# Placing the dense pairs at the borders of a graph kernel's walks

### What does this kernel compute?

```
# third layer: six steps over the edges
for _ in range(6):
    agg = segment_sum(x[row], col); message = relu((agg / deg) @ W_h.T + b)
    x = x + message
# fourth layer: one graph convolution, and a dense product
h = tanh(gcn_conv(x, edge_index, W1, b1))
return h @ W2 + b2
```

### What was edited?

The list of slots is built differently. Ahead of walk 0 there is still one lone pair; ahead of each of walks 1 to 5 there are two. The last slot of walks 0 to 4 holds its two iterations alone. Walk 5 keeps its four pairs, and four pairs are left for the last hop in place of five. The work is the same, in another order: 11 lone pairs instead of 5, 30 pairs in the slots of walks 0 to 4 instead of 35.

```diff
-    ALONE3, LAST_PAIRS = STEPS - 1, IT // 2 - 3
+    LONE, LAST_PAIRS = 2, IT // 2 - 3
     for w in range(STEPS):
-        if w < ALONE3:
+
+        for _ in range(LONE if w else 1):
             slots.append(Slot3(left.popleft(), ()))
         for i in range(0, IT, 2):
-            with_pair = w < STEPS - 1 or i // 2 < LAST_PAIRS
+            with_pair = i < IT - 2 if w < STEPS - 1 else i // 2 < LAST_PAIRS
             slots.append(Slot3(left.popleft() if with_pair else None, (w * IT + i, w * IT + i + 1)))
```

### Where does the old version spend its time?

How to read it: one execution, slowest core, us unless ns; L and a number is a source line. 1 busy time by engine, 2 the same in 40 slices (tenths; PEclk the granted TensorE clock), 3 DMA queues, 4 the chain that set the end, 5 groups by cost and what they waited for, 6 DMA issues and landing times. The chain is left out here.

```text
span 3403.8 us, 47154 instructions
## 1 busy us (share of the span) xinstructions
PE 2600.9 (76%) x11513; PEld 1637.8 (48%) x11513; DVE 2210.1 (65%) x8375; ACT 2003.6 (59%) x4380; POOL 1431.0 (42%) x1505
## 2 busy tenths in 40 slices
PE   5878777787777799999983667888888887775740
PEld 2555444555555544444442224565656555553520
DVE  6656777788977633333335548888888887876630
ACT  2779777767786545555546556666666665543510
POOL 6576665464426400000000006464646464544466
PEclk8899888989788999999995668899999998766875
DMA  4767554555656533333338555454545444333211
GB/s 96 200 194 210 159 149 135 174 165 165 198 170 184 165 120 135 136 136 136 136 114 244 199 199 159 151 165 145 159 149 157 153 153 141 103 99 101 93 57 41
DMA packets 528606, 505.66 MB, mean 149 GB/s; under 512 B 57710, under 2 KB 389589, under 8 KB 528250
## 3 DMA queue, kind: packets, MB, share of 16 engines
q1 hardware_dynamic: 477166, 416.41, 38.2%
q0 software_dynamic: 47184, 85.73, 9.3%
q10 hardware_dynamic: 4028, 0.99, 0.1%
HBM read 247.20 MB, written 260.19 MB: 149 GB/s over the span
## 5 line engine op out<-in xcount | busy, mean ns | idle before, releaser
L1760 POOL DMA_INDIRECT h_G<-step_tab,row_i x294 | 290.2, 987 | 498.7 <-DMA step_tab<-l_NR 254.8
L1760 POOL DMA_INDIRECT h_M<-step_tab,row_i x294 | 280.5, 954 | 199.3 <-PE h_P L1864 100.7
L789 PE MATMUL a_PA<-a_H,w 128*128 128x512 f32 x504 | 277.0, 680 | 91.1 <-ACT a_H L946 87.8
L1509 DVE TENSOR_SCALAR b_Y<-b_BP,col 128x512 f32<-128x512 f32 x148 | 111.1, 751 | 350.8 <-PE b_BP L1463 350.8
L208 ACT ACTIVATE l_ln_sd<-l_ln_mv,lneps 128x8 f32<-128x8 f32 (+1 forms) x136 | 41.0, 302 | 427.3 <-DVE l_ln_mv L2066 378.3
L1463 PE MATMUL b_BP<-b_Z,w 128*128 128x512 f32 x592 | 266.3, 592 | 0.0
L1491 ACT ACTIVATE b_Z<-b_BQ,bn 128x512 f32<-128x512 f32 x148 | 115.0, 777 | 256.8 <-PE b_BQ L1455 256.6
L2102 DVE TENSOR_TENSOR_SCAN h_T<-keep,h_T,h_P 128x512 f32<-128x512 bf16 x196 | 223.4, 1140 | 49.8 <-PE h_P L1864 36.5
L1551 POOL TENSOR_TENSOR b_d<-b_d,neghalf 128x1 f32<-128x1 f32 x1 | 0.6, 572 | 591.7 <-DVE b_d L1542 591.7
L270 POOL DMA_INDIRECT h_G<-msg_tab,row_i x147 | 141.6, 964 | 216.5 <-issue 108.6
L239 ACT ACTIVATE a_HI<-a_X,a_ln_nm,a_ln_rs 128x128 f32<-128x128 f32 x490 | 201.1, 484 | 22.5 <-DVE a_ln_nm L222 22.5
(11 more groups left out here) (355 smaller groups left out, 6706.2 us busy)
## 6 DMA issues: line engine op xcount, KB each, us to landing
b_HI<-hin_tab SPq DMA_DIRECT2D x148, 256.0 KB, 2.7
y_tab<-b_Y SPq DMA_DIRECT2D x148, 256.0 KB, 2.0
l_Y<-y_tab SPq DMA_DIRECT2D x148, 256.0 KB, 3.5
l_X<-x_tab SPq DMA_DIRECT2D x148, 256.0 KB, 4.2
x_tab<-a_X SPq DMA_DIRECT2D x112, 256.0 KB
hin_tab<-a_HI SPq DMA_DIRECT2D x112, 256.0 KB
a_XR<-in_x SPq DMA_DIRECT2D x97, 256.0 KB, 3.9
out_rows<-l_O SPq DMA_DIRECT2D x97, 256.0 KB, 2.3
```

The costliest lines, as they stand in the source:

```text
L789: nc.tensor.matmul(PA[b][:, 0:nt * P], w[:, :], h[b][:, 0:nt, :].rearrange("p t d -> p (t d)"), start=True, stop=True).then_inc(done, 1)
L1760: pool.indirect_dma_start(out=GR_[i % 2][b][:, k, :], out_offset=None, in_=table[:, :], in_offset=bass.IndirectOffsetOnAxis(ap=row_i[:, t ...
```

### How long did it take before?

| | |
|---|---|
| median of 3 runs | 3405.4 us (3403.73 to 3406.06) |
| profiled execution, its span | 3405.53 us, 3403.8 us |
| mean granted TensorE clock | 0.859 |
| PE busy | 2600.9 us (76%) |
| DVE busy | 2210.1 us (65%) |
| ACT busy | 2003.6 us (59%) |
| POOL busy | 1431.0 us (42%) |

### What was expected?

VectorE was taken to set the pace where the change acts. Terms 56 + 20 - 28 - 12 - 8 gave about +28 us, VectorE idle time some 20; +24 was taken, so 3429 us, range 3413 to 3445.

### Did it help?

The kernel now needs 1.7% more time.

The changed kernel took 3461.3 us (median of 8 runs, 3453.5 to 3466.3) against 3402.6 us for the kernel before on the same chips (8 runs): a ratio of 1.0171, 95% interval 1.016 to 1.0183. That is 59 us slower. The profiled execution took 3459.13 us, span 3457.4 us (first to last instruction), 53.6 us more than the span before.

A forecast was written before the change was run, and what follows sets the result against it.

The forecast's parts named there:

- picture of a lone pair as a chain of waits: Lone slots: a lone pair is a chain of latencies, 16.55 us with an estimated 9 us of VectorE work; useful only to cover a gather.
- The second lone pair: At each of four borders: a second lone pair adds about 14 us (16.55 less an absent predecessor's tail), 56 us in all.
- The first slot of a walk: Start of a walk: the first slot, a little longer than the others, may give back 2 us four times, 8 us.
- The slot without a pair: Last slot of walks 0 to 4: some 15.5 us against 21.2, giving back 5 to 6 us five times, 28 us.
- The last border, +20 us before its pairless slot: Border to walk 5: two lone pairs, 30 us, replace waits of 8.64 us and about 10 us, so 20 us more.
- the last hop, -12 us: Last hop: a slot takes 30.7 us with a pair, an estimated 18 to 19 without, so 12 us pass to the end.
- The cut from +28 to +24 us: Whole sum: terms gave about +28 us, a count of VectorE idle time some 20, so +24 was taken.
- The way in which it would have been faster: Borders: pairless last slot and its successor take 11 us each, borders cost nothing more, about 3393 us; faster given 0.11.

### Why was the prediction wrong?

The prediction was slower, 3429 us with a range of 3413 to 3445; the time was 3461.3 us. Its direction was right, and so was its picture of a lone pair as a chain of waits whose second copy at a border covers nothing that needs covering. The size was short by more than half: it forecast +24 us and +59 were measured. Two of its terms failed, the price of the second lone pair and what the walks give back.

**The main cause.** A pair is the dense work on two groups of 512 node rows; in a walk slot it runs beside two iterations of a walk over the edges, a lone pair has a slot to itself. Five pairs were moved out of walk slots, where taking one out shortens the slot by about 5 us (21.2 to 16.35), into slots of their own, which take 15.6 to 18.6 us. The pair's VectorE work is the same in both places; alone, its waits for ScalarE and TensorE are bare. At the border from walk 1 to walk 2 VectorE idled 24.5 us after the change and 13.9 before, while its work stayed at 47 us. With the first four borders changed alone the kernel took 3453.4 us against 3399.5 before, which is nearly all of the loss. The last border (to walk 5) and the last hop (the fourth layer's aggregation) changed alone made no measurable difference (3403.2 us). Letting ScalarE write a pair's normalized rows twice, a link of 3.2 us, lengthened the span by 3.4 us for each of 11 lone pairs, and by 1.2 us for each of 11 pairs that share a slot.

**The second lone pair, put at 14 us at each of four borders: mis-sized.** The reasoning was that the first of two lone pairs has no tail of a predecessor in it and is short. It was only 0.4 to 1.0 us shorter than the single one, 15.6 to 15.9 us, although at the border to walk 2 ScalarE worked only 5.1 us in it; the second, which has that tail, took 17.6 to 18.6. The four pairs of lone slots take 136.0 us where four single ones took 66.3: 17.4 us for each added one, 70 us instead of 56.

**The first slot of a walk, said to give back 2 us four times: it did not.** It took 23.2, 22.5, 23.2 and 24.5 us in walks 1 to 4, before 23.2 to 23.3. Why stays open: with the second lone pairs moved ahead of the first walk it did take 21.6 us in three of the four. With the slots without pairs, 30 us were to come back in the first four walks (22 and 8); 20 did (the walks took 3.7, 5.0, 5.7 and 6.0 us less). These two shortfalls, 14 us of the lone pairs' price and 10 us of what comes back, are the miss at the four borders: +49.3 us in the traces where the terms of the sum gave +25.6.

**The slot without a pair, put at 15.5 us: close.** It took 15.2 to 16.8 us in walks 0 to 3, from its first scan to the next row addition. In walk 0 it saved only some 3.5 us, since the paired slots behind the first there take 20.1 to 20.5 us, not 21.2.

**The last border, +20 us before its pairless slot, and the last hop, -12 us: near in sum, partly by luck.** Two lone pairs there took 33.6 us, not 30, walk 4 with its slot without a pair gave back 2.3 us, not 5.6, and the first slot of walk 5 gave back 10.9 us for an expected 10. Up to the start of the last hop this border cost 18.9 us, against 14.4 with its pairless slot; with this border and the last hop changed alone it cost 10.3, so the two traces lie on either side of the forecast. The last hop gave back 12.3 us by the time the scatter started, but not as forecast: its slot that lost the pair took 23.3 us, not 18 to 19, and the slot behind it went from 24.4 to 17.1.

**The cut from +28 to +24 us, since a count of VectorE's idle time gave some 20: wrong way.** The measured idle time grew by 10.6 us at one border alone, and four borders are like it.

**The way in which it would have been faster** needed a slot without a pair and the lone slot behind it to take 11 us each. They took 16.35 and 15.60.

Of the other explanations, the lower TensorE clock is a small part: with part of the idle TensorE time in the lone slots filled, the granted clock of the two slots at one border rose from 0.64 and 0.83 to 0.78 and 1.00, and the kernel gained 5.7 us of span, 3 us of it at the borders; the second of the two slots still took 17.17 us at full clock. In the first the pair's own products stayed slow, and an estimate from their durations puts that at 2 us a border. The gathers do not set the length of the lone slots: with the five second lone pairs moved ahead of the first walk, where GpSimd had hardly a gather to issue (2.15 us of work), five lone slots took 89.6 us, and the borders became shorter by 89.6 us. That kernel's span was 11.0 us shorter than the changed kernel's, for a cause in the walks that was not isolated.

The ScalarE link has a price that can be read in two ways. The trace shows 3.17 us for eight 128x128 activations with two per-partition operands. The Trainium skill's page "ScalarE: Activation LUTs", section "What ACT_TABLE_LOAD costs", gives 186 ns + 0.833 ns a column, 93 ns for each such operand and 93 ns of overlap between neighbours; an estimate from that is 8 x 386 + 93 ns, or 3.18 us, and the trace agrees.

### What carries over to other kernels?

Fill work costs what it adds to the slot that takes it, not its busy time: price a move as the slot's length with and without the piece, at both ends. A piece with 7 to 9 us of VectorE work in a chain over three engines cost some 5 us beside other work and 16 to 19 us alone. Leave a piece alone only where a wait stands bare, and no more of them than the wait is long: one lone pair covered each gather here, and the second stood beside nothing. At the last border too one was enough: with a single lone pair there the first slot of walk 5 took 28.3 us, with two 28.0 to 29.0, with none 39.9.

### What did the runs show of the hardware that was not expected?

The granted clock of TensorE fell in the lone slots, to 0.64 and 0.83, after a last slot at 0.90; in the first of them TensorE waited 8.15 us for ScalarE before its first product. These are means of stretches. Two products of line 1823, of one form, in the first and in the second lone slot of the changed kernel:

```profile
2384.02 2.08 PE L1823 MATMUL l_XB<-l_NR,ident 128*128 128x512 f32 x2
...
2403.26 1.12 PE L1823 MATMUL l_XB<-l_NR,ident 128*128 128x512 f32 x2
```

That is about the ratio of the two levels of the clock, 1.2 and 2.4 GHz, so the first two ran at the lower. With transposes added that nothing reads, the second lone slot came to a granted clock of 1.00, but only 0.45 us of its 17.62 came back. In the first lone slot the transposes had ended, TensorE waited 3.33 us for ScalarE, and the two products took 2.08 us again.
